# One of eight gathered tiles of rows made by one-hot matmuls in the last layer of a graph network

### What does this kernel compute?

```python
def _L3_gnn_ref(x, edge_index, edge_attr, W, edge_w, b):
    src, dst = (edge_index[0], edge_index[1])
    xw = x @ W
    ew = edge_attr @ edge_w
    msg = xw[src] * ew
    out = jax.ops.segment_sum(msg, dst, num_segments=x.shape[0])
    out = out + b
    return out
...
    x = _layernorm(x + _L3_gnn_ref(x, edge_index, edge_attr_16, L3_gnn_W, L3_gnn_edge_w, L3_gnn_b), axis=-1)
```

### What was edited?

In units 0 to 75 (`HYB` = 76) GpSimd gathers seven tiles (`HT` = 7). The rows of the eighth are made on TensorE: the table is kept in SBUF as a sum of three bf16 parts (`T3`: rounded, rest rounded, last rest), VectorE compares the sources of the 128 edges, spread over the partitions into bank 5 by a matmul, with the 25 x 128 node numbers, and 25 x 3 matmuls sum the rows into bank 6. ScalarE copies them beside the gathered ones. The tile of unit u+1 is summed in three parts during unit u. Banks 5 and 6 are cleared for the sums after unit 75, and units 76 to 100 stay as they were. The bias is added in chunks, and the first index copies and the flag's test change places with it.

GpSimd:

```diff
-            def rows_of(r, k):
+            def rows_of(r, k, tiles):
 
                 pool.wait_ge(gathered_used, k)
                 pool.wait_ge(idx_ready, k)
-                gather(r, lambda r, t: G[:, r, t, :], table_d, rows_got)
-
-            with pool.Fori(0, NU // 3) as i:
+                gather(r, lambda r, t: G[:, r, t, :], table_d, rows_got, tiles)
+
+            with pool.Fori(0, HYB // 3) as i:
                 for r in range(3):
-                    rows_of(r, i * 3 + (r + 1))
-            rows_of(0, NU - 1)
-            rows_of(1, NU)
+                    rows_of(r, i * 3 + (r + 1), HT)
+            for u in range(HYB // 3 * 3, NU):
+                rows_of(u % 3, u + 1, HT if u < HYB else U)
```

VectorE:

```diff
+            def hot_src_of(r, k):
+
+                v.wait_ge(src_spread, k)
+                for j in range(0, NT, GT):
+                    ins = tt(hot_src[:, r, j:j + GT, :], ps[:, 5, 0:P].unsqueeze(1).broadcast_to([P, GT, P]),
+                             wide(node_id[:, j:j + GT], P), ALU.is_equal)
+                ins.then_inc(hot_src_ready, 1)
+
+            def table_rest(m):
+                c, w = CHUNKS[m]
+                v.wait_ge(hi_ready, chunk_base(5) + m + 1)
+                tt(T[:, c:c + w, :], T[:, c:c + w, :], T3[:, c:c + w, 0, :], ALU.subtract).then_inc(r_ready, 1)
+
+            def table_last(m):
+                c, w = CHUNKS[m]
+                v.wait_ge(mid_ready, chunk_base(5) + m + 1)
+                tt(T3[:, c:c + w, 2, :], T[:, c:c + w, :], T3[:, c:c + w, 1, :], ALU.subtract).then_inc(t3_ready, 1)
...
                 v.wait_ge(gathered_used, k)
                 windows_of_unit(u, r).then_inc(hotd_ready, 1)
+                if ahead:
+                    v.wait_ge(tile_summed, k)
+                    hot_src_of((r + 2) % 3, k + 2)
                 v.wait_ge(rows_got[r], got_n)
                 if more:
                     v.tensor_copy(idx[:, r, :], src_e[:, bass.ds((u + 3) * U, U)]).then_inc(idx_ready, 1)
                 for h in range(2):
                     v.wait_ge(e_ready, k2 + h)
+                    if h and hybrid:
+                        v.wait_ge(tile_in, k)
                     sl = G[:, r, 4 * h:4 * h + 4, :]
                     tt(sl, sl, ps[:, 7, :].rearrange("p (t f) -> p t f", t=4), ALU.mult).then_inc(msg_ready, 1)
                     if h == 0:
                         v.sem_inc(ea_taken, 1)
```

ScalarE:

```diff
+            def table_first(m):
+                c, w = CHUNKS[m]
+                act.wait_ge(*z_taken(first_item["last"] + m))
+                act.copy(T3[:, c:c + w, 0, :], T[:, c:c + w, :]).then_inc(hi_ready, 1)
+
+            def table_mid(m):
+                c, w = CHUNKS[m]
+                act.wait_ge(r_ready, chunk_base(5) + m + 1)
+                act.copy(T3[:, c:c + w, 1, :], T[:, c:c + w, :]).then_inc(mid_ready, 1)
...
+            def tile_out(r, k):
+                act.wait_ge(tile_summed, k + 1)
+                act.copy(G[:, r, HT, :], ps[:, 6, 0:P]).then_inc(tile_in, 1)
+
+            tile_out(0, 1)
+            with act.Fori(0, HYB // 3) as i:
                 for r in range(3):
                     turn_unit(r, i * 3 + (r + 1))
-            turn_unit(0, NU - 1)
-            turn_unit(1, NU)
+                    tile_out((r + 1) % 3, i * 3 + (r + 2))
+            for u in range(HYB // 3 * 3, NU):
+                turn_unit(u % 3, u + 1)
```

TensorE:

```diff
+            def spread_src(u):
+                mm(ps[:, 5, 0:P], ones_2, src_two[:, bass.ds(u * P, P)], start=True, stop=True).then_inc(src_spread, 1)
+
+            def tile_rows(r, part):
+
+                for j in range(NT * part // 3, NT * (part + 1) // 3):
+                    for k in range(3):
+                        ins = mm(ps[:, 6, 0:P], hot_src[:, r, j, :], T3[:, j, k, :], start=(j == 0 and k == 0),
+                                 stop=(j == NT - 1 and k == 2))
+                if part == 2:
+                    ins.then_inc(tile_summed, 1)
...
             def product_unit(b, col, r, u, i):
+                ahead = b * UB < HYB - 1
+                if ahead:
+                    pe.wait_ge(hot_src_ready, u + 2)
+                    pe.wait_ge(tile_in, u + 1)
...
+                if ahead:
+                    tile_rows((r + 1) % 3, 0)
                 pe.wait_ge(et_in, u + 1)
                 for h in range(2):
                     if h:
@@ -1545,6 +1656,11 @@
                     for t in range(4):
                         ins = mm(ps[:, 7, t * P:(t + 1) * P], ea_t[:, r, :], EWB[:, 4 * h + t, :], start=True, stop=True)
                     ins.then_inc(e_ready, 1)
+                    if ahead:
+                        tile_rows((r + 1) % 3, h + 1)
+                if ahead:
+                    pe.wait_ge(hot_src_ready, u + 3)
+                    spread_src(u + 3)
                 pe.wait_ge(hotd_ready, u + 1)
                 for t in range(U):
                     if t == 4:
...
+            by_bank(product_unit, range(5))
+            pe.wait_ge(tile_in, HYB)
+            for b in (5, 6):
+                zero_bank(b)
+            by_bank(product_unit, (5, 6))
```

More of the change, by code:

```diff
@@ L53 @@
 BLOCKS = U * P // SLOTS
+HYB = 5 * 15 + 1
+HT = U - 1
 NOWHERE = 30000
@@ L164, in quick_program @@
         next_i = big[0:NU, 6200:6201].bitcast(I32)
+        src_row = big[0:NU, 12400:12400 + P].bitcast(BF16).rearrange("u (k c) -> u k c", k=2)
+        high_i = big[0:NU, 12540:12540 + P].bitcast(I32)
         pos_i = big[0:NU, 1000:1000 + 2 * U * P].bitcast(I32).rearrange("p (a c) -> p a c", a=2)
@@ L207, in quick_program @@
         sum_t = T[:, :, :].rearrange("p j f -> p (j f)")
+        hot_src = work[:, 0:3 * NT * P // 2].bitcast(BF16).rearrange("p (b j e) -> p b j e", b=3, j=NT)
+        src_two = work[0:2, 4800:4800 + (HYB + 2) * P // 2].bitcast(BF16)
+        ones_2 = work[0:2, 4700 + (HYB + 4) * P // 2:4700 + (HYB + 5) * P // 2].bitcast(BF16)
         ps = ctx.enter_context(nc.psum_tensor("quick_ps", [P, 8, 512], F32))
@@ L216, in quick_program @@
         wlist_d = nc.dram_tensor("quick_wlist", [P, 5, COLS], BF16).ap()
+        two_d = nc.dram_tensor("quick_two", [2, NU * P], BF16).ap()
         loaded = sem("loaded")
@@ L226, in quick_program @@
         set_up = sem("set_up")
-        ZEROS, X_TAIL, BN, IDENT, WEIGHTS, CHECKED = range(1, 7)
+        ZEROS, X_TAIL, BN, LOW_ROW, IDENT, WEIGHTS, CHECKED, ROOTS, LISTS, SCALES, EDGE_SCALES, ONES_2 = range(1, 13)
         pos_ready = sem("pos_ready")
@@ L259, in quick_program @@
         pair_free = sem("pair_free")
-        lists_done = sem("lists_done")
         sums_in = sem("sums_in")
         max_free = sem("max_free")
-        sq_out = sem("sq_out")
         sq_in = sem("sq_in")
-        dis_out = sem("dis_out")
-        low_row_ready = sem("low_row_ready")
         low_row_out = sem("low_row_out")
@@ L271, in quick_program @@
         look_taken = sem("look_taken")
-        out_e_ready = sem("out_e_ready")
         out_e_rooted = sem("out_e_rooted")
@@ L295, in quick_program @@
         xw_out = sem("xw_out")
+        two_in = sem("two_in")
+        src_spread = sem("src_spread")
+        hot_src_ready = sem("hot_src_ready")
+        tile_summed = sem("tile_summed")
+        tile_in = sem("tile_in")
         et_ready = sem("et_ready")
@@ L408, in _ @@
                 load(vec[:, i:i + 1], a[n].rearrange("(d o) -> d o", o=1), slow=True)
-            sp.wait_ge(low_row_ready, 1)
+            sp.wait_ge(set_up, LOW_ROW)
             sp.dma_start(low_d.rearrange("o (u c) -> (o u) c", u=NU), low_row).then_inc(low_row_out, 16)
-            sp.wait_ge(sq_out, 1)
+            sp.dma_start(two_d.rearrange("k (u c) -> u k c", u=NU), src_row).then_inc(low_row_out, 16)
+            sp.wait_ge(set_up, ROOTS)
             sp.dma_start(roots_d[0:1, :].rearrange("o (j p) -> p (o j)", p=P), deg[:, SQ, :],
@@ L424, in low_load @@
                              ).then_inc(low_got[r], 16)
-            sp.wait_ge(low_row_out, 16)
+            sp.wait_ge(low_row_out, 32)
             sp.wait_ge(wl_out, 16)
-            sp.wait_ge(lists_done, 1)
+            sp.wait_ge(set_up, LISTS)
             for r in range(4):
@@ L436, in _ @@
             low_load(NU - 1, 0)
-            sp.wait_ge(dis_out, 1)
+            sp.wait_ge(set_up, SCALES)
             sp.dma_start(roots_d[1:2, :].rearrange("o (j p) -> p (o j)", p=P), deg[:, SQ2, :],
@@ L477, in _ @@
                 sp.dma_start(EWB[t * EK:(t + 1) * EK, t, :], a["L3_gnn_edge_w"]).then_inc(ewb_zero, 16)
+            sp.wait_ge(p_ready, first_item["last"])
+            sp.dma_start(src_two, two_d[:, 0:(HYB + 2) * P]).then_inc(two_in, 16)
             for k in range(first_item["last"], NI):
@@ L510, in _, with gather @@
         def _(pool):
-            def gather(r, out_of, table, arrived):
+            def gather(r, out_of, table, arrived, tiles):
                 pool.sem_inc(scr, 1)
-                for t in range(U):
+                for t in range(tiles):
```

(110 more changed lines are left out.)

### What does the profiler show before the change?

How to read it: one execution, slowest core, us unless ns; L and a number is a source line. 1 busy time by engine, 2 the same in 40 slices (tenths; PEclk the granted TensorE clock), 3 DMA queues, 4 the chain that set the end, 5 groups by cost and what they waited for, 6 DMA issues and landing times.

```text
span 2943.5 us, 59089 instructions
## 1 busy us (share of the span) xinstructions
PE 2365.1 (80%) x23439; PEld 1792.3 (61%) x23439; DVE 1311.1 (45%) x2540; ACT 662.4 (23%) x1499; POOL 810.0 (28%) x837
## 2 busy tenths in 40 slices
PE   4598898878777778999999999577777767775674
PEld 3588444457676778745545455566667667675563
DVE  8998457878888879700001011322222222222224
ACT  2355570036776750001111110100000000000000
POOL 3000000000000000000000000477777777777772
PEclk9555899967888888999999999555555565557755
DMA  5100004540000001100000000222222222222221
GB/s 153 33 0 0 15 8 144 175 54 3 4 4 4 4 7 52 37 1 1 1 1 1 1 1 1 61 58 57 58 59 57 58 59 59 57 59 57 57 59 41
DMA packets 102288, 114.61 MB, mean 39 GB/s; under 512 B 39632, under 2 KB 73589, under 8 KB 101847
## 3 DMA queue, kind: packets, MB, share of 16 engines
q0 software_dynamic: 27456, 57.92, 7.3%
q1 hardware_dynamic: 74650, 53.94, 6.9%
HBM read 106.17 MB, written 8.09 MB: 39 GB/s over the span
## 4 chain that ended last, share of the span: by engine, by line
PE 42%; POOL 24%; issue 16%; DVE 12%; DMA 2%; SPq 1%; DVEq 1%; another core or an unknown queue 0%; ACT 0%; POOLq 0%; ACTq 0%
POOL quick_big L514 24%; PE quick_ps L1354 23%; PE quick_ps L1508 4%; DVE quick_hot_high L868 3%; PE quick_ps L1423 3%; PE quick_ps L1413 3%; PE quick_ps L1305 3%; PE quick_ps L1445 2%; PE quick_ps L1312 2%; SPq L365 1%; DVE quick_hot_high L712 1%; DVE quick_hot_high L696 1%; DMA quick_big<-quick_low 1%; DVE quick_X L814 1%; PE quick_ps L1307 1%
## 5 line engine op out<-in xcount | busy, mean ns | idle before, releaser
L514 POOL DMA_INDIRECT quick_big<-quick_table,quick_idx x808 | 783.3, 969 | 2039.3 <-DVE quick_idx L961 1793.4
L1546 PE MATMUL quick_ps<-quick_big 128*128 128x128 f32 x1616 | 401.9, 427 | 292.3 <-DVE quick_big L973 256.4
L1546 PEld LDWEIGHTS quick_ps<-quick_big 128*128 128x128 f32 x1616 | 344.1, 315 | 350.1 <-DVE quick_big L973 284.5
L1354 PE MATMUL quick_ps<-quick_A,quick_T 128*128 128x512 fp8e4 (+1 forms) x2625 | 536.8, 361 | 15.5 <-DVE quick_T L740 15.5
L1354 PEld LDWEIGHTS quick_ps<-quick_A,quick_T 128*128 128x128 bf16 x2625 | 225.2, 99 | 269.4 <-issue 39.3
L1552 PEld LDWEIGHTS quick_ps<-quick_big 128*128 128x128 f32 x1616 | 345.7, 324 | 0.0
L1552 PE MATMUL quick_ps<-quick_big 128*128 128x76 f32 x1616 | 344.9, 405 | 0.0
L969 DVE COPY quick_idx<-quick_src_e 128x8 int32 (+1 forms) x98 | 16.9, 172 | 577.2 <-DMA quick_big<-quick_table,quick_idx 577.2
L1226 ACT COPY quick_big<-quick_ps 128x128 f32<-128x128 f32 x101 | 26.9, 266 | 1004.8 <-PE quick_ps L1540 1004.8
L973 DVE TENSOR_TENSOR quick_big<-quick_big,quick_ps 128x512 f32<-128x512 f32 x202 | 139.0, 688 | 234.7 <-PE quick_ps L1546 216.0
L1413 PE MATMUL quick_ps<-quick_hot_high,quick_hot_low 64*128 64x25 bf16 x9600 | 155.0, 173 | 103.5 <-DVE quick_hot_high L868 88.9
(11 more groups left out here) (193 smaller groups left out, 2361.7 us busy)
## 6 DMA issues: line engine op xcount, KB each, us to landing
quick_big<-quick_low SPq DMA_DIRECT2D x101, 256.0 KB, 3.8
quick_big<-quick_table,quick_idx POOLq DMA_INDIRECT x808
quick_big<-in_edge_attr_dram SPq DMA_DIRECT2D x200, 64.0 KB, 1.7
quick_wlist<-quick_big SPq DMA_DIRECT2D x1, 2080.0 KB, 7.5
quick_T<-quick_wlist SPq DMA_DIRECT2D x1, 2080.0 KB, 14.3
quick_table<-quick_T SPq DMA_DIRECT2D x6, 256.0 KB, 2.3
out_dram<-quick_X SPq DMA_DIRECT2D x1, 1536.0 KB
quick_dis_e<-in_c_base_dram SPq DMA_DIRECT2D x1, 404.0 KB
```

The costliest lines, as they stand in the source:

```text
L514: pool.indirect_dma_start(out=out_of(r, t), out_offset=None, in_=table[:, :], in_offset=bass.IndirectOffsetOnAxis(ap=idx[:, r, t:t + 1], a ...
L1354: ins = mm(p_bank(k)[:, 0:wide_n], parts[:, j, part, :], A8[:, j, c * P:c * P + wide_n], start=(j == 0 and part == 0), stop=(j == NT - 1 a ...
L1546: ins = mm(ps[:, 7, t * P:(t + 1) * P], ea_t[:, r, :], EWB[:, 4 * h + t, :], start=True, stop=True)
```

### How fast was the old version?

| | |
|---|---|
| time, three runs | 2942.41 us (2932.23 to 2950.32) |
| the profiled execution | 2945.71 us, span 2943.5 us |
| busy, whole span | PE 2365.1, DVE 1311.1, ACT 662.4, POOL 810.0 us |
| chain that ended last | PE 42%, POOL 24%, issue 16%, DVE 12% |
| edge sums, 1500 to 1840 us | PE busy 340.00 us, granted clock 0.98 |
| units of the last layer, 1875 to 2895 us | PE busy 736.88, DVE 221.08, ACT 26.60, POOL 776.15 us, granted clock 0.55 |

### Faster or slower?

Faster: a run takes 3.3% less time than it did.

The changed kernel took 2851.9 us (median of four runs, 2845.1 to 2857.4) against 2945.6 us of the kernel before: a ratio of 0.967, with an interval of 0.964 to 0.971. It was timed once more on another chip: 2851.5 us against 2948.8 us, ratio 0.966 (0.962 to 0.971). The profiled execution took 2857.4 us; its span is 2855.5 us.

The account below looks back on a forecast made before the run. GpSimd's gathers were taken to bound the last layer, with PE and VectorE close behind after the change; 0.9 us saved in 76 units, nearly 70 us, less a few for splitting the table, gave 2877 us, range 2845 to 2950.

Parts of the forecast that it names:

- That GpSimd paces the layer: Last layer, 1875 to 2895 us: GpSimd busy 776 us plus 244 us issuing fill the stretch; a unit costs eight gathers, 10.2 us.
- 95 us at most: Units 0 to 75 of the last layer: upper limit of the gain from one gather of 1.25 us less in 76 units.
- 8.2 us for PE at the full clock: PE's old and one-hot work in a changed unit: 8.2 us at the full clock, estimated by halving both shares.
- 4.2 us for the comparisons: VectorE's five added comparisons of 640 elements in a changed unit: 4.2 us on top of its 2.2 us.
- 9.3 us a unit: Changed units of the last layer: expected 9.3 us each, with seven gathers needing 9.0 us and PE and VectorE limits close.
- The way to the other side: Changed units: clock stays near 0.7, PE needs 11.5 us a unit, time near 3040 us; slower by over 1% given 0.16.

### Why was the prediction right?

The main cause: in units 0 to 75 of the last layer GpSimd issues seven gathers instead of eight, 1.248 us each, and its gathers set the unit before and after the change. The unit fell from 10.16 to 8.76 us, and the time from 2945.6 to 2851.9 us. With the one-hot work kept and the eighth gather put back, the unit went back to 10.00 us and the time to 2938.8 us, 8 us below the kernel before on that chip (2947.2 us); on another chip it stayed 37 us below it, of which more at the end. The clock is not the cause: in two traces of the kernel before it was 0.53 and 0.70, and the unit 10.16 us in both. With the gather left out and no one-hot work at all, the unit was 8.94 us and the last layer about as long as after the change (983.1 against 978.6 us). So the gather is the gain, and its replacement is nearly free, since PE at the full clock needs 8.29 us a unit for the old and the new work together.

Point by point:

- **That GpSimd paces the layer** was read from the waits: in 1020 us POOL was busy or issuing, and waited 0.6 us for PE. This was right, and it holds after the change (1.2 us of waiting for PE in 470 us).
- **95 us at most** for 76 gathers of 1.25 us was nearly all realised: 93.7 us by the times, 97.9 us in the last layer of the two traces. That it came so near is in part luck, for smaller terms cancel. PE's second unit starts 10.6 us later after the first gather, because the table is split and the first tile summed before. Most of this is given back: GpSimd, three buffers ahead, lost 1.9 us to it, and PE then works at 8.29 us a unit, its own pace, for 16 units. Gathers stretched beside VectorE's window comparison cost 13.5 us in units 1 to 75 before and 3.6 us after. And the 25 units that still have eight gathers became longer, 10.45 against 10.26 us, 4.5 us in all, with 25 stretched gathers of 200 against 15.
- **8.2 us for PE at the full clock**, found by halving the low-clock durations, was right: 8.29 us in the first 16 units, and 8.29 us in nearly all units when only six gathers were issued. The granted clock was 1.00 from 2040 to 2510 us, against 0.53 before.
- **4.2 us for the comparisons** (scaled from 0.69 us for 512 elements; the sum gives 4.3) was a little high: 0.75 us each, 3.75 us for five. They read PSUM, and none of the 228 gathers that began within one took longer than 0.96 us.
- **9.3 us a unit** was the mis-sized term. The prediction had 9.0 us for seven gathers, which carries the old stretched gathers along (the one of 1.54 us that it read stands for about a third of the units: 24 in 75), and added 0.3 us for hand-overs between PE and VectorE. Measured are 8.76 us: seven gathers at 1.248 us are 8.74 us, the 0.17 us a unit of stretched gathers was nearly gone (0.02 us in units 18 to 75), and the hand-overs cost nothing that shows: POOL waited 1.2 of 470 us for PE, which is 0.47 us a unit quicker than the gathers, with a ring of three buffers between them. The gain was 94 us where 65 were forecast, so that the time lies near the lower end of the range.
- **The way to the other side**, a clock held between its levels with PE at 11.5 us a unit, did not come: PE was busy 456 of 470 us from 2040 to 2510 us and was granted 1.00 there, the 2.4 GHz level. Without the one-hot work the granted clock of the units was 0.65, and even then PE did not hold up the gathers.

The Trainium skill, in "GPSIMD Engine Reference", section 1 (Specifications), says that GpSimd's SBUF interfaces are shared with VectorE, with contention from instructions that have two SBUF inputs. The trace after the change agrees: of 37 gathers that began within a window comparison (two SBUF inputs) 36 were stretched, to 1.39 us on average, and of 695 others 2. In the other traces it depends on when the gather begins (see the last section).

What stays open: on one chip the kernel with eight gathers and the one-hot work gained 37 us on the kernel before, on another 8 us, with the same unit in both traces. The kernel before was slower on the first chip (2968.2 us), no trace shows it there, and the cause stays open. Why fewer gathers fall on the comparison beside the one-hot work was not tested either.

### What carries over to other kernels?

Where a queue of small indirect DMAs sets the pace, count its issue slots: work that goes to an engine with slack gains a slot for each instruction that it replaces, until the next engine's own pace is reached, here 8.29 against 8.74 us. An engine that has slack at a low clock can take more work than its busy share suggests, since the work itself can raise the granted clock; size the added work at both levels. And a late start behind a buffered producer is mostly not lost, as long as the consumer's own pace is shorter: here the producer lost 1.9 us of 10.6.

### What was not expected of the hardware?

Not every gather that begins within a VectorE comparison of two SBUF inputs is stretched: before the change 39 of the 72 gathers that began within such a comparison took over 1.05 us (and none of the other 736), with seven gathers and no one-hot work 46 of 62, after the change 36 of 37. The start decides, to a few hundredths of a microsecond. Two pairs from the trace of the kernel before:

```profile
2309.61 0.79 DVE L685 TENSOR_TENSOR quick_big<-quick_const,quick_rel_e 128x608 f32<-128x608 f32 x1
2309.68 1.53 POOL L514 DMA_INDIRECT quick_big<-quick_table,quick_idx  x1 [0.30 <-issue]
...
2330.80 0.85 DVE L685 TENSOR_TENSOR quick_big<-quick_const,quick_rel_e 128x608 f32<-128x608 f32 x1
2330.83 0.94 POOL L514 DMA_INDIRECT quick_big<-quick_table,quick_idx  x1 [0.30 <-issue]
```

In all eight traces, each of the 331 gathers that began 0.04 to 0.60 us after the start of the comparison ended 1.60 to 1.61 us after that start, some 0.82 us after the comparison's end: 1.56 us long when it began at 0.04 us, 1.12 us at 0.48 us. The 62 that began in its first 0.036 us took the usual 0.94 to 0.95 us, and there the comparison took longer, 0.82 to 0.86 us in place of 0.79 us. So of the two the one that begins a little later is held up.

A comparison with one input in PSUM, though as long (0.75 us) and five times as frequent, stretched none of 228. So a unit with eight gathers took 10.00 us beside the one-hot work, with PE at the full clock, and 10.16 us before the change: only 5 of 590 gathers were stretched in the first case and 24 of 600 in the second.
